# A new order of the lead, and keys packed in interleaved rows and by thirds

### Which function is being tuned?

```python
q = (layernorm(x) @ Wq + bq)   # 16 heads of 8
k, v = ctx @ Wk + bk, ctx @ Wv + bv
x = x + tanh(g_xattn[l]) * (softmax(q k^T * 8**-0.5) v @ Wo + bo)
x = x + tanh(g_ffn[l]) * ffn_l(layernorm(x))
# ffn_0: 16 expert heads, weighed by a gate; ffn_1: a shared expert and 8 experts, the best 2 weighed
```

### What was edited?

It changes the order of work and the form of some DMAs; products, splits and maxima are the same ones.

- Step -2: K comes before Q (`FIRST_AT`), its splits at places 3 to 5. For pass 0 ScalarE makes the rounded copies of two thirds (before: VectorE).
- Step -1: all places up to 27 hold only batch 0's maxima; T is at 28, and K and V, X and Q of batch 1 come behind it. Pass 1 has no early products (`early(1)` is 0): its 39 maxima products are all in step 0.
- Step 0: the K places are 18 later than in a full step (in step -1 before, 16 later).
- `pack` uses six DMAs for queries and six for keys, each of 16 rows of `Kp` or `Qp` with a stride of 6 rows. For batch 0 the first third of the keys is written and packed first (`first_keys`); TensorE waits for the rest at unit 12.
- SP: in `load_the_rest` the clearing write of the query scratch comes ahead of rows and context 1; contexts 2 and 3 and the weights `f0_w` come behind batch 0's packs. From step 0 on `write_keys` comes ahead of `shift_rows` and `write_queries`.
- GpSimd alternates quarters of `Qm` with thirds of the split for passes 0 and 1; its two fills at the start go to ScalarE (ones) and VectorE (Qp), in the first block.
- The first two experts' weights are loaded in step 6 ahead of the shifts, the others behind them with a semaphore of their own (`rest_in`), for which ScalarE waits in the mixture.
- The sums for the gate's directions (`sim_sq`, `sim_sum`) move from the start of step -1 behind T; TensorE waits for `f0_w` in step 2 instead of step 0.
- `IDLE_FILL` has other numbers and places: fewer at T and the first score, more in the join of the last pass, and new ones in the mixture.

```diff
@@ -59,8 +59,12 @@
-PARTS_AT = [(2 * HD * sum(PARTS - m for m in range(n)), PARTS - n) for n in range(PARTS)]
-EARLY = 12
+BLOCKS = [(k_part, q_part) for k_part in range(PARTS) for q_part in range(PARTS - k_part)]
+NBLOCK = len(BLOCKS)
+def early(j):
+    return 0 if j == 1 else 12
@@ -94,8 +99,11 @@
-FIRST_AT = {("X", 0): 1, ("Q", 0): 2}
-SECOND_LATER, SOONER = 16, 38
+FIRST_AT = {("X", 0): 0, ("K", 0): 1, ("Q", 0): 2, ("K", 1): 3, ("K", 2): 4}
+FIRST_SPLIT_AT = (3, 4, 5)
+LEAD_T, LEAD_M, THIRD_LATER = 28, 27, 18
+LEAD_AT = {"T": 0, "K": 1, "V": 1, "X": 14, "Q": 15}
+SOONER = 38
@@ -109,10 +117,11 @@
-def _slot_users():
-    late = MAXES - EARLY
-    users = [(M_START + n * (M_END - M_START) // (late - 1), "M", EARLY + n) for n in range(late)]
-    users += [(N_START + n * (UNITS - N_START) // EARLY, "N", n) for n in range(EARLY)]
+def _slot_users(step):
+    first, soon = early(step + 1), early(step + 2)
+    late = MAXES - first
+    users = [(M_START + n * (M_END - M_START) // (late - 1), "M", first + n) for n in range(late)]
+    users += [(N_START + n * (UNITS - N_START) // soon, "N", n) for n in range(soon)]
@@ -122,7 +131,8 @@
-IDLE_FILL = {"first": 6, (-2, "K", 0): 5, (-1, "T", 0): 7, "score": 10, (8, "O", 0): 2, (8, "A", 0): 3, (8, "RX", 0): 11}
+IDLE_FILL = {"first": 6, (-1, "T", 0): 3, "score": 2, (8, "O", 0): 2, (8, "A", 0): 3, (8, "W", 0): 3, (8, "RX", 0): 18,
+             (8, "RL", 0): 4, "end": 6, "routed": 5, "rows": 4}
@@ -179,18 +188,22 @@
-    return at + SECOND_LATER if step == STEPS[1] and kind == "K" else at
+    if step == STEPS[1] and kind == "M":
+        return at * LEAD_M // 48
+    if step == STEPS[1] and kind in LEAD_AT:
+        return LEAD_T + LEAD_AT[kind] + 2 * i + (kind == "V")
+    return at + THIRD_LATER if step == STEPS[2] and kind == "K" else at
 def users_of(step):
...
 def product_of(j, n):
-    return (j - 2, "N", n) if n < EARLY else (j - 1, "M", n)
+    return (j - 2, "N", n) if n < early(j) else (j - 1, "M", n)
@@ -198,7 +211,11 @@
 def key_split_at(step, i):
-    return K_SPLIT_AT[i] + (SECOND_LATER if step == STEPS[1] else 0)
+    if step == STEPS[0]:
+        return FIRST_SPLIT_AT[i]
+    if step == STEPS[1]:
+        return LEAD_T + LEAD_AT["K"] + 2 * i + 1
+    return K_SPLIT_AT[i] + (THIRD_LATER if step == STEPS[2] else 0)
@@ -377,10 +394,15 @@
...
-        PACKS = 16 * 2 * PARTS
+        PACKS = 16 * 2 * NBLOCK
+        FIRST_THIRD = 3 * QUADS
+        def packed(j):
+            return PACKS * (j // 2 + 1) - (0 if j % 2 else PACKS // 2)
@@ -429,9 +452,15 @@
+            @block.scalar
+            def _(act):
+                act.wait_ge(init, 1)
+                nc.scalar.activation(ones_bf, ones[0:SH, 0:1].to_broadcast([SH, NK]), ACT.Copy).then_inc(ones_ok, 1)
             @block.vector
             def _(dve):
...
+                nc.vector.memset(Qp[:].rearrange("p b m -> p (b m)").bitcast(F32), 0.0).then_inc(init, 1)
@@ -445,41 +474,63 @@
-                    sp.dma_start(rows[:], ap["rows"].partition_broadcast(P)).then_inc(rows_in, 16)
-                    sp.dma_start(ctx_sb[:, 1, :], ap["ctxT"][cols(1, DC), :]).then_inc(ctx_in[1], 16)
-                    sp.wait_ge(ones_ok, 1)
+                    sp.dma_start(qscr.rearrange("b t r c -> (b t r) c"), Qp[0:ROWS, 0, 0:MROWS]).then_inc(q_clear, 16)
...
-                    sp.wait_ge(qp_clear, 1)
-                    sp.dma_start(qscr.rearrange("b t r c -> (b t r) c"), Qp[0:ROWS, 0, 0:MROWS]).then_inc(q_clear, 16)
-                    sp.dma_start(env["f0_w"], ap["f0_w"]).then_inc(experts_in, 16)
-                    for b in range(2, B):
-                        sp.dma_start(ctx_sb[:, b, :], ap["ctxT"][cols(b, DC), :]).then_inc(ctx_in[b], 16)
+                    sp.dma_start(rows[:], ap["rows"].partition_broadcast(P)).then_inc(rows_in, 16)
+                    load_context(1)
+                def load_context(b):
+                    sp.dma_start(ctx_sb[:, b, :], ap["ctxT"][cols(b, DC), :]).then_inc(ctx_in[b], 16)
+                def pack_queries(j, landed):
+                    for n, (_, q_part) in enumerate(BLOCKS):
+                        sp.dma_start(Qp[n:ROWS:NBLOCK, j % 2, 0:MROWS], qscr[j % 2, q_part]).then_inc(landed, 16)
+                def pack_keys(j, some, landed):
+                    for n, (k_part, _) in enumerate(BLOCKS):
+                        src = kscr[j % 2, k_part, :, some].rearrange("(r g) n -> r g n", g=PAIRS)
+                        sp.dma_start(Kp[n:ROWS:NBLOCK, j % 2, :, some], src).then_inc(landed, 16)
                 def pack(j):
-                    nb = j % 2
...
-                    for q_part, (r, count) in enumerate(PARTS_AT):
-                        dst = Qp[r:r + count * 2 * HD, nb, 0:MROWS]
-                        src = qscr[nb, q_part].unsqueeze(0).to_broadcast([count, 2 * HD, MROWS])
-                        sp.dma_start(dst, src).then_inc(pack_in[nb], 16)
-                    sp.wait_ge(k_out, 16 * (j + 1))
-                    for r, count in PARTS_AT:
-                        src = kscr[nb, 0:count, :, 0:NK].rearrange("t (r g) n -> (t r) g n", g=PAIRS)
-                        sp.dma_start(Kp[r:r + count * 2 * HD, nb, :, :], src).then_inc(pack_in[nb], 16)
+                    pack_queries(j, pack_in[j % 2])
+                    sp.wait_ge(k_out, 16 * (j + 2))
+                    pack_keys(j, slice(0, NK), pack_in[j % 2])
+                def write_some_keys(j, some):
+                    sp.dma_start(kscr[j % 2, :, :, some].rearrange("t p n -> p t n"), ks[:, :, some]).then_inc(k_out, 16)
                 def write_keys(j):
...
-                    sp.dma_start(kscr[j % 2, :, :, 0:NK].rearrange("t p n -> p t n"), ks[:]).then_inc(k_out, 16)
+                    write_some_keys(j, slice(0, NK))
+                def first_keys():
+                    write_queries(0)
+                    sp.wait_ge(k_split, 1)
+                    write_some_keys(0, slice(0, CUT[1]))
+                    sp.wait_ge(q_out, 32)
+                    pack_queries(0, first_in)
+                    sp.wait_ge(k_out, 16)
+                    pack_keys(0, slice(0, CUT[1]), first_in)
+                    sp.wait_ge(k_split, NTH)
+                    write_some_keys(0, slice(CUT[1], NK))
+                    shift_rows(0)
+                    sp.wait_ge(k_out, 32)
+                    pack_keys(0, slice(CUT[1], NK), pack_in[0])
+                    load_context(2)
+                    load_context(3)
+                    sp.dma_start(env["f0_w"], ap["f0_w"]).then_inc(experts_in, 16)
...
@@ -496,42 +547,63 @@
+                def first_weights():
+                    sp.wait_ge(space_free, 1)
+                    for dst, src in ((env["sgu_raw"], sgu), (env["sdn"], sdn),
+                                     (env["wgu_raw"][:, 0:FIRST], wgu[0:FIRST].rearrange("e d f -> d e f"))):
+                        sp.dma_start(dst, src).then_inc(raw_in, 16)
                 def prefetch(step):
-                    sgu, sdn, wgu, wdn = moe_w
-                    if step == 6:
-                        sp.wait_ge(space_free, 1)
-                        for dst, src in ((env["sgu_raw"], sgu), (env["sdn"], sdn),
-                                         (env["wgu_raw"], wgu.rearrange("e d f -> d e f"))):
-                            sp.dma_start(dst, src).then_inc(raw_in, 16)
-                    if step == 7:
+                    if step == STEPS[-3]:
+                        sp.dma_start(env["wgu_raw"][:, FIRST:], wgu[FIRST:].rearrange("e d f -> d e f")).then_inc(rest_in, 16)
+                    if step == STEPS[-2]:
...
+                sgu, sdn, wgu, wdn = moe_w
...
-                for step in STEPS:
-                    if coming(step) is not None:
+                first_keys()
+                for step in STEPS[1:]:
+                    if coming(step) is not None and step > STEPS[1]:
...
+                        if step == STEPS[-3]:
+                            first_weights()
+                    if prep(step) is not None and step > STEPS[1]:
+                        write_keys(prep(step))
+                    if coming(step) is not None and step > STEPS[1]:
...
-                        write_keys(prep(step))
+                        if step <= STEPS[1]:
+                            write_keys(prep(step))
...
             @block.gpsimd
             def _(pool):
...
@@ -539,10 +611,15 @@
...
+                def spread_and_split(step, j):
+                    wait_read(pool, step, "Q")
+                    for n in range(QM_PARTS):
+                        spread_part(j, n)
+                        if n < NTH:
+                            split_third(j, n)
@@ -554,15 +631,11 @@
-                nc.gpsimd.memset(ones_bf, 1.0).then_inc(ones_ok, 1)
-                nc.gpsimd.memset(Qp[:].rearrange("p b m -> p (b m)"), 0.0).then_inc(qp_clear, 1)
...
-                            spread_queries(step, prep(step))
-                            pool.wait_ge(ones_in, 16)
```

(27 more changed lines are left out.)

70 lines of the change are left out of this document (41 added, 29 removed).

### What does the profiler show before the change?

How to read it: one execution, slowest core, us unless ns; L and a number is a source line. 1 busy time by engine, 2 the same in 40 slices (tenths; PEclk the granted TensorE clock), 3 DMA queues, 4 the chain that set the end, 5 groups by cost and what they waited for, 6 DMA issues and landing times. The chain is left out here.

```text
span 510.8 us, 13986 instructions; the slowest of 8 cores (503.8 to 510.8 us)
## 1 busy us (share of the span) xinstructions
PE 447.1 (88%) x5310; PEld 334.8 (66%) x5310; DVE 330.0 (65%) x978; ACT 303.2 (59%) x692; POOL 158.9 (31%) x153
## 2 busy tenths in 40 slices
PE   4867878997899898989898989999979688799996
PEld 4445646765677676867685768677656456677874
DVE  5858485877764877387738684678754303696663
ACT  1541555884775686468657666578778486364331
POOL 6536370243232514070506150432000040154510
PEclk9996887997999998999899989999999879899999
DMA  7959583187048303750077006900691940000000
GB/s 177 251 134 167 115 137 57 43 147 107 2 103 137 58 3 81 124 92 4 9 169 119 4 2 139 154 5 7 149 142 47 336 133 3 0 2 1 1 0 17
DMA packets 19274, 43.15 MB, mean 84 GB/s; under 512 B 4865, under 2 KB 6369, under 8 KB 19081
## 3 DMA queue, kind: packets, MB, share of 16 engines
q1 hardware_dynamic: 19209, 42.27, 41.3%
HBM read 32.04 MB, written 10.08 MB: 82 GB/s over the span
## 5 line engine op out<-in xcount | busy, mean ns | idle before, releaser
L658 ACT ACTIVATE probs<-scores 128x400 f32<-128x400 f32 (+1 forms) x384 | 177.4, 507 | 75.1 <-PE scores L1086 74.2
L998 PE MATMUL slot<-k_r,Qm 128*128 128x480 f32 (+1 forms) x312 | 140.0, 482 | 14.0 <-DVE mx L753 7.2
L1086 PE MATMUL scores<-Qp,Kp 99*128 99x200 bf16 (+1 forms) x768 | 124.7, 261 | 7.9 <-ACT probs L658 6.0
L753 DVE TENSOR_REDUCE mx<-slot 128x1 f32<-128x484 f32 x104 | 68.3, 657 | 58.5 <-PE slot L998 58.3
L1086 PEld LDWEIGHTS scores<-Qp,Kp 99*128 99x128 bf16 (+1 forms) x768 | 60.9, 105 | 54.7 <-issue 23.3
L1100 PE MATMUL o_ps<-probs,V 128*9 128x100 f32 (+1 forms) x3072 | 89.3, 259 | 2.7 <-issue 2.7
L1100 PEld LDWEIGHTS o_ps<-probs,V 128*9 128x9 f32 (+1 forms) x3072 | 64.7, 93 | 21.7 <-issue 10.4
L998 PEld LDWEIGHTS slot<-k_r,Qm 128*128 128x128 f32 x312 | 60.4, 202 | 26.5 <-DVE mx L757 11.0
L638 ACT ACTIVATE over<-slot 128x480 f32<-128x480 f32 x104 | 60.0, 577 | 20.0 <-PE slot L998 19.8
L757 DVE CUSTOM_DVE_ANT_0 over<-slot,over 128x480 f32<-128x480 f32 x104 | 67.6, 650 | 4.1 <-PE slot L998 3.4
L528 POOL TENSOR_TENSOR key_space<-key_space 128x480 f32<-128x480 f32 (+1 forms) x24 | 26.9, 1120 | 112.1 <-DVE key_space L741 106.8
(11 more groups left out here) (238 smaller groups left out, 632.4 us busy)
## 6 DMA issues: line engine op xcount, KB each, us to landing
kscr<-key_space SPq DMA_DIRECT2D x8, 1083.0 KB, 8.3
Kp<-kscr SPq DMA_DIRECT2D x8, 1083.0 KB
Kp<-kscr SPq DMA_DIRECT2D x8, 722.0 KB
expert_space<-in_f_wgu SPq DMA_DIRECT2D x1, 4096.0 KB, 17.3
Kp<-kscr SPq DMA_DIRECT2D x8, 361.0 KB
ctx<-in_ctxT SPq DMA_DIRECT2D x4, 541.5 KB, 14.7
expert_space<-in_f_w SPq DMA_DIRECT2D x1, 2048.0 KB, 19.4
Qp<-qscr SPq DMA_DIRECT2D x8, 150.0 KB
```

The costliest lines, as they stand in the source:

```text
L658: nc.scalar.activation(probs[0:w, n % NP_], scores[0:w, n % NE, 0:QW], ACT.Exp).then_inc(exped, 1)
L753: now_read(nc.vector.tensor_reduce(mx[:, 0, i:i + 1], src[:, 0:CUT[1]], AX.X, ALU.max), step, kind, n)
L998: last = nc.tensor.matmul(slot[:, 0:CUT[part + 1] - CUT[part]], rounded(Qm[:, j % 2, cols(i // NTH, P)]), rounded(k_r[:, j % 2, CUT[part]: ...
L1086: last = nc.tensor.matmul(scores[0:KW[n], unit % NE, cols(a, 2 * NQ)], Kp[0:ROWS + SH, nb, g, KS[n]:KS[n] + KW[n]], Qp[0:ROWS + SH, nb, co ...
```

### What were the times without the change?

| | us |
|---|---|
| median of 3 runs | 512.02 (511.43 to 512.76) |
| profiled execution | 512.93 |
| its span, slowest core (6) | 510.8 |
| spans of the cores | 503.8 to 510.8 |
| busy in the span: TensorE, VectorE, ScalarE, GpSimd | 447.1, 330.0, 303.2, 158.9 |

### What did the forecast say?

TensorE bounds full passes (49.6 of 53.9 us busy), so gains lie in lead, pass 0 and pass 7. -14.7 up to pass 1's start, -5.0 pass 7, +1.2 tail: -18.5 from 512.93, less 0.9, gives 493.5 us; range 487 to 502.

### Faster or slower?

The kernel now needs 3.4% less time.

The changed kernel takes **494.5 us** (median; 492.9 to 495.7) against 512.35 us of the kernel before in the same runs: a ratio of 0.966, 95% interval 0.962 to 0.970. The forecast was 493.5 us. The profiled execution took 495.7 us, a span of 493.7 us on its slowest core and 2.0 us around it. Executions in which the cores of one die show a lower clock and a longer time are left out of every median and ratio here.

What follows compares the result with a forecast made beforehand.

Steps and rivals of the forecast that it cites:

- Step (a), start: Start of the lead: fills moved off GpSimd put the second block 1 us later, at no cost.
- Step (b), keys first: Lead: with K before Q, the first maximum product comes at 13.9 us against 16.81, 2.9 us won.
- Step (c): Lead: 13 unbroken maxima tiles at 1.15 us, last reduced at 29.2; shifts split at 30.8 instead of 49.66.
- a sign of being right: Lead: last maximum of batch 0 at 28 to 31 us, with tiles 1.15 us apart.
- Steps (d) and (e): Lead: keys' write lands at 33, VectorE's queue behind it gives first score at 40.5 instead of 57.4, -16.9 us.
- Pass 0: 12 more products add 3.7 us, a shorter wait for the keys' write takes 1.5: 44.3 becomes 46.5.
- Rival A: Pass 0 takes 52 us or more, waiting for batch 1's key write; 499 to 505 us total; chance 0.19.
- Passes 1 to 6: Same products and engines; SP's twelve pack issues, 7.7 us, cost nothing.
- Pass 7: ScalarE's 4.06 us wait for the first expert's weights goes: -5.0 us, bounds -4.1 and -5.8.
- Tail: Behind the last score: more fills cost 2.1 us, faster products return 0.9: +1.2, bounds -1 and +2.5.
- their time goes with the bytes: Packs: three key DMAs move 2,166 KB at share 1.07, so fixed costs overlap and bytes set the time.
- Rivals C and D: Packs served one by one: C 2.8 us each, 507 us, chance 0.03; D 5.5 each, +84 us, chance 0.04.

Runs made afterwards that it cites:

- e5: Changed kernel, but batch 0's keys written and packed whole, with the shifts' write behind those packs: 497.6 us, ratio 0.968 to the kernel before.
- e8: Changed kernel, but GpSimd spreads two quarters of batch 0's queries, then waits for VectorE's rounded difference before splitting keys: 492.8 us, ratio 0.963.
- e12: Changed kernel, but batch 0's query product comes before the product of its keys' first third: 494.2 us, ratio 0.967.
- e10: Kernel of e8, but TensorE multiplies nine identity tiles in pass 0 ahead of T's wait for the maxima: 491.6 us, ratio 0.960.
- e11: Kernel of e8, but T, the transposed product of the maxima, stands three units later in pass 0: 489.5 us, ratio 0.956.
- e6: Changed kernel, but batch 1's first 12 of 39 maxima products come before pass 0 again: 496.3 us, ratio 0.965.
- e2: Changed kernel, but all experts' weights come in one load behind the last shifts, on one semaphore: 497.6 us, ratio 0.973.
- e3: Kernel before the change, plus only the early load of the first two experts' weights in step 6: 510.9 us, ratio 0.997.
- e4: Changed kernel, but each pack DMA fills 16 neighbouring partitions instead of every sixth one: 521.7 us, ratio 1.016 to the kernel before.
- e9: Changed kernel, but in pass 0 the last third of batch 2's keys and its split come 6 units sooner: 495.9 us, ratio 0.965.
- e13: Kernel of e11, but T stands three units later in passes 1 to 5 as well: 489.3 us, ratio 0.951.
- e1: Changed kernel with the fills of the join and the mixture as before the change: 497.1 us, ratio 0.970.

### Why the prediction held, and which of its steps did not

The time and the sum of -18.5 us came out (-17.9 by the medians, -18.2 by the means of the cores), and the main mechanism is there: the maxima unbroken (read from the trace, 39 products in 15.1 us; not undone by itself), and the shifts no longer behind a pack (e5). But several terms missed, and the closeness of the sum is luck: against the means of the cores pass 0 is off by +1.1 us, pass 1 by -1.7, pass 7 by +1.4 and the tail by -0.8, and they cancel.

- **Step (a), start.** VectorE's clear of Qp takes 1.45 us, and the second block starts at 3.70 us instead of 3.38. It costs nothing, as said.
- **Step (b), keys first: failed.** 13.9 us was forecast for the first maximum product, it was 16.22 (15.8 in the mean). I priced the difference and copies by VectorE alone, although GpSimd splits at the same time; e8 gives 14.84. And the order itself is worth nothing (e12).
- **Step (c).** Tiles are 1.15 us apart as forecast; late by (b) and by about one more us, the last is reduced at 32.4 us instead of 29.2 and the shifts are split at 34.3 instead of 30.8. 32.4 lies outside the 28 to 31 that I had named as a sign of being right.
- **Steps (d) and (e): right in size, wrong in the link.** I had the keys' write land at 33 and VectorE wait for it. The write was issued at 27.6, and at 34.76 what VectorE waits for last is ScalarE; on core 6 alone it still waits for the write, 1.31 us. What sets 41.65 us is the chain behind T: batch 1's keys, values, normalisation, X and Q. The maxima were 3.2 us late and on seven cores the chain waited for no DMA, so 40.5 and 40.9 (mean) agree by two misses.
- **Pass 0.** 46.5 forecast, 46.8 on core 2, 46.1 in the mean; but not by its terms. The forecast adds 2.2 us to core 6's 44.3; the mean grew by 3.3, from 42.7. The wait for the keys' write is gone (0.2 us on core 0, none elsewhere), and a wait for VectorE at T took its place, 3 us and a clock at half with it. The prediction had nothing at T. Rival A had pass 0 hand time back, but through the keys' write. e10 and e11 show that it is worth 1.7 and 2.7 us of pass 0.
- **Passes 1 to 6: one miss.** Pass 1 is 1.7 us shorter, forecast as nothing. e6, which brings the 12 products back, gives 0.9 of it back; the rest is open. The new place of the keys' write ahead of the shifts on SP's queue was not tried by itself.
- **Pass 7.** -5.0 forecast, -3.6 measured, and 3.5 to 4.1 in e2 and e3. The wait of 4.06 us on core 6, from which I priced it, was the longest of the eight; they run from 1.7 to 4.1 us, 3.1 in the mean. On core 6 itself pass 7 fell by 6.0 us. The mechanism was right; its size was that of one core and not of the mean.
- **Tail.** +1.2 forecast. It is +1.6 on a core whose clock holds, +0.4 in the mean and a gain on the slow cores. I saw the clock only as a credit of 0.9 us within one core, not as the thing that makes the slowest core.
- **The packs.** I said that at a DMA share of 1.07 "their time goes with the bytes". The bytes are the same, and the share over the span fell from 40.9% to 33.1% (core 4). Rivals C and D, twelve slow packs, did not come; no engine waits for a pack. The Trainium skill's fixed 2.0 us for each DMA ("DMA: Bandwidth & Descriptors", section "Anatomy of one DMA — SWDGE (gpsimd) path", for DMAs that GpSimd issues) doesn't show in the time here. What I didn't see is that six packs of 16 rows need interleaved rows: with neighbouring rows they cost 25 to 27 us (e4), which is more than the whole gain.
- **Not tried by themselves:** the fills moved at the start, the new order of the first loads, the pack in thirds without the shifts' new place, and the old three packs in the new order. What each of them is worth stays open.

### What carries over to other kernels?

When a pack is cut into more DMAs, look at which partitions each one covers: with the bytes and the packets unchanged, that alone moved this kernel by 25 to 27 us. Price a VectorE instruction with two inputs in SBUF, or a copy within it, twice, alone and beside GpSimd, and read from the timeline which of the two it will be. When a wait goes, ask what the same engine waits for next in that pass: the remedy was other work in the place of the wait (e11), which left pass 0 1.0 us shorter than fills did (e10), and both beat an earlier place for the keys' last third (e9); and in passes that several engines fill (e13) it brought 0.1 to 0.3 us each. Price a term from all cores, not from the slowest alone: its wait may be the longest of the eight.

### What did the runs show of the hardware?

- A difference of 128x480 with both inputs in SBUF (L813) takes 0.65 us alone and 1.55 to 1.57 beside GpSimd, a copy (L817) 0.40 and up to 1.30, a 128x100 one (L867) 0.20 and 1.09; a reduction of PSUM 0.66 in both.
- A DMA share near 1 is occupied time, not a rate: between 36 and 50 us core 4 of the changed kernel has 0.90 at 220 GB/s, that of e4 0.88 at 108 GB/s.
- With slow packs (e4, core 6), TensorE stops four times for 3 to 7 us without any semaphore, each time 1.2 to 1.7 us behind the end of a 16 KB packet of the instruction queue. That the packs cause it is not shown.
- From the last score to the end a core takes 81.7 to 81.8 us while its clock holds and 86.2 when it falls (e1); with fills that cost 1.6 us all eight take 83.3 to 83.4.
